# One load for the output weights, and their product with ga made for all batches ahead of the loop

### What does this kernel compute?

```python
def step(carry, qkv):
    ...
    return ((s, z), qs / (qz + 1e-06))
...
values = values.transpose(1, 0, 2, 3).reshape(B, S, D)   # column h*8 + m: head h, value m
return values @ Wo + bo
...
ga = (2 * (ga >= 0) - 1) * jnp.maximum(jnp.abs(ga), 0.25)
...
x = x + ga * _L0_attn_ref(h, ...)
```

### What does the change do?

The rows of `wo` are loaded in their own order (column h*8 + m of the values) by one DMA, where eight had put them in the order m*16 + h; VectorE therefore writes `val` with a stride of 8 elements (32 bytes). The product of the output weights with ga is made for all 8 batches by two VectorE operations of 128x512 in the setup, from PSUM, ahead of VectorE's `step(0, 2)`. ScalarE's two copies of ga to SBUF go, the products in the loop and their semaphore waits go, and TensorE waits once, ahead of `step(0, 3)`.

```diff
--- before.py
+++ after.py
@@ -114,14 +114,13 @@
 
         w_qkv = sa("w_qkv", [P, 3 * P])
         w_o = sa("w_o", [P, P])
-        w_o_ga = sa("w_o_ga", [P, P])
         cond_sb = sa("cond_sb", [B, D])
         condT = sa("condT", [P, 3, B])
         spread = sa("spread", [B, B, P])
         modT = sa("modT", [P, 6, B])
         mod1 = sa("mod1", [P, 2])
         mod2 = sa("mod2", [P, 2])
-        ga_bc = sa("ga_bc", [P, B * D])
+        wo_ga = sa("wo_ga", [P, B * D])
         g_raw = sa("g_raw", [B, D])
         g_sgn = sa("g_sgn", [B, D])
         g8 = sa("g8", [B, D])
@@ -290,8 +289,7 @@
             for k, (w, b_) in enumerate(((wq, bq), (wk, bk), (wv, bv))):
                 load(w_qkv[:, ts(k, P)], w, w_loaded)
                 load(bias_row[0:1, ts(k, P)], b_.rearrange("(a n) -> a n", a=1), w_loaded)
-            for m in range(HD):
-                load(w_o[m * HEADS:(m + 1) * HEADS, :], wo.rearrange("(h m) n -> m h n", m=HD)[m], w_loaded)
+            load(w_o[:], wo, w_loaded)
             load(bo_8[:], bo.rearrange("(a n) -> a n", a=1).to_broadcast([B, P]), w_loaded)
 
             load(raw_r[:], gate_w, w2_loaded)
@@ -522,9 +520,8 @@
                     pe.wait_ge(s["valT_done"], m + 1)
                     if valid(n):
                         pe.wait_ge(s["qT_done"], n + 1)
-                    pe.wait_ge(s["woga_done"], b5 + 1)
                     mm(ps_q[:, 256:384], ones_b[:], gabo_parts[:, ts(b5, D)], start=True, stop=False)
-                    mm(ps_q[:, 256:384], valT[:, c5 % 2, :], w_o_ga[:], start=False, stop=False)
+                    mm(ps_q[:, 256:384], valT[:, c5 % 2, :], wo_ga[:, ts(b5, D)], start=False, stop=False)
                     mm(ps_q[:, 256:384], ident[:], x_all[:, ts(m, P)], start=False, stop=True)\
                         .then_inc(s["y_done"], 1)
 
@@ -565,7 +562,7 @@
                     last.then_inc(s["inter_done"], 1)
 
             step(0, 0)
-            pe.wait_ge(w_loaded, 128 + 16 * (HD - 1))
+            pe.wait_ge(w_loaded, 128)
             pe.wait_ge(s["dve_const"], 1)
             pe.wait_ge(s["setup_dve"], 9)
             step(0, 1)
@@ -588,6 +585,7 @@
             step(0, 2)
             pe.wait_ge(s["setup_act"], 5)
             pe.wait_ge(s["setup_dve"], 16)
+            pe.wait_ge(s["woga_done"], 2)
             pe.wait_ge(s["dve_const"], 3)
             for c in range(3, CPB):
                 if c == 5:
@@ -831,10 +829,7 @@
             A(dw[:, UNITS - 1, :], ps_i[:, 2 * P:3 * P], ACT.Copy)
             A(dw_hi[:, UNITS - 1, :], ps_i[:, 2 * P:3 * P], ACT.Copy)
             A(rwT[:], ps_i[:, 384:384 + E], ACT.Copy).then_inc(s["setup_act"], 1)
-            A(dw[:, 0:UNITS - 1, :].rearrange("p u d -> p (u d)"), ps_c[2][:], ACT.Copy)
-            act.wait_ge(s["setup_pe"], 5)
-            A(ga_bc[:, 0:512], ps_q[:], ACT.Copy)
-            A(ga_bc[:, 512:1024], ps_s[:], ACT.Copy).then_inc(s["setup_act"], 1)
+            A(dw[:, 0:UNITS - 1, :].rearrange("p u d -> p (u d)"), ps_c[2][:], ACT.Copy).then_inc(s["setup_act"], 1)
             for c in range(2, CPB):
                 step(0, c)
             with act.Fori(1, B) as b:
@@ -992,15 +987,9 @@
                 if valid(v):
                     dve.wait_ge(s["rec_done"], v + 1)
                     wait_count(dve, "valT_ps", v - 1)
-                    V.tensor_tensor(val[:, c4 % 2, :].rearrange("p (m h) -> p m h", m=HD), num[:, 0:HD, :],
+                    V.tensor_tensor(val[:, c4 % 2, :].rearrange("p (h m) -> p m h", m=HD), num[:, 0:HD, :],
                                     rec.rearrange("p (o h) -> p o h", o=1).broadcast_to([P, HD, HEADS]),
                                     ALU.mult).then_inc(s["norm_done"], 1)
-
-                def next_w_o_ga():
-
-                    if valid(m) and c5 == CPB - 1 and (is_reg or b < B):
-                        dve.wait_ge(s["y_done"], m + 1)
-                        V.tensor_tensor(w_o_ga[:], w_o[:], ga_bc[:, ts(b, D)], ALU.mult).then_inc(s["woga_done"], 1)
 
                 def sum_over_d():
                     if not valid(n):
@@ -1014,7 +1003,6 @@
 
                 pairs = c % 2 == 0 and (is_reg or no <= NCH + 4)
                 sum_over_d()
-                next_w_o_ga()
                 if pairs:
 
                     lo, hi = pair_cols(b, c)
@@ -1043,7 +1031,7 @@
             dve.wait_ge(s["setup_dve"], 2)
             V.tensor_tensor(condT[:, 2, :], ps_t[:, 0:B], condT[:, 1, :], ALU.mult).then_inc(s["setup_dve"], 1)
 
-            dve.wait_ge(w_loaded, 128 + 16 * (HD - 1))
+            dve.wait_ge(w_loaded, 128)
             V.tensor_scalar(bias_row[0:1, 0:2 * P], bias_row[0:1, 0:2 * P], 1.0, None, ALU.add)\
                 .then_inc(s["setup_dve"], 1)
             dve.wait_ge(s["setup_dve"], 4)
@@ -1088,12 +1076,16 @@
                         last = V.tensor_tensor(lo[:, UNITS - 1, :], ps_i[:, ts(k, P)],
                                                hi[:, UNITS - 1, :].bitcast(F32), ALU.subtract)
                     last.then_inc(s["setup_dve"], 1)
+                    dve.wait_ge(s["setup_pe"], 5)
+                    for half, bank_ in enumerate((ps_q, ps_s)):
+                        V.tensor_tensor(wo_ga[:, ts(half, 512)].rearrange("p (b d) -> p b d", d=D),
+                                        bank_[:].rearrange("p (b d) -> p b d", d=D),
+                                        w_o[:].rearrange("p (o d) -> p o d", o=1).broadcast_to([P, 4, D]),
+                                        ALU.mult).then_inc(s["woga_done"], 1)
                 if c == 3:
                     dve.wait_ge(s["const_all"], 1)
                     V.tensor_tensor(dw_lo[:, UNITS - 1, :], dw[:, UNITS - 1, :], dw_hi[:, UNITS - 1, :].bitcast(F32),
                                     ALU.subtract).then_inc(s["dwlo_done"], 1)
-                    dve.wait_ge(s["setup_act"], 5)
-                    V.tensor_tensor(w_o_ga[:], w_o[:], ga_bc[:, 0:D], ALU.mult).then_inc(s["woga_done"], 1)
                 if c == 6:
                     dve.wait_ge(x_loaded[1], 16)
                 step(0, c)
```

### Where does the old version spend its time?

One profiled execution on the slowest core, in us unless ns is written; L12 is line 12 of the kernel. 1 busy time (PEld: TensorE's weight loads), 2 busy tenths in 40 slices (PEclk: granted clock), 3 DMA queues, 4 the chain that ended last, 5 costly groups with the idle time before them and its releaser, 6 DMA issues.

```text
span 549.8 us, 12013 instructions
## 1 busy us (share of the span) xinstructions
PE 509.8 (93%) x2639; PEld 379.9 (69%) x2655; DVE 436.2 (79%) x1061; ACT 354.1 (64%) x995; POOL 241.9 (44%) x349
## 2 busy tenths in 40 slices
PE   2699999999999999999999975599999999999996
PEld 1567777777777777777777754377777777777774
DVE  5789999998999999999989997856666665666654
ACT  1536777777777777777777755355556565656653
POOL 4456777777787787777786852100000000000000
PEclk9989999999999999999999995889999999999999
DMA  5900011000000000000000101001000000100001
GB/s 143 282 2 2 2 39 39 30 8 38 38 3 35 38 38 0 38 38 38 0 38 38 41 16 61 1 0 40 20 19 19 19 19 19 38 19 19 19 20 38
DMA packets 25000, 18.65 MB, mean 34 GB/s; under 512 B 2427, under 2 KB 20758, under 8 KB 24982
## 3 DMA queue, kind: packets, MB, share of 16 engines
q1 hardware_dynamic: 24982, 18.44, 10.9%
HBM read 5.85 MB, written 4.19 MB: 18 GB/s over the span
## 4 chain that ended last, share of the span: by engine, by line
PE 72%; issue 8%; DVE 8%; POOL 5%; ACT 3%; SPq 1%; DVEq 1%; POOLq 0%; DMA 0%; ACTq 0%
PE ps_c L504 14%; PE ps_a L464 5%; POOL kv L381 3%; PE ps_q L614 2%; PE ps_i L614 2%; PE ps_s L644 2%; PE ps_a L463 2%; PE ps_i L563 2%; PE ps_c L644 2%; PE ps_q L615 2%; PE ps_t L614 2%; PE ps_t L616 2%; PE ps_a L614 2%; PE ps_q L616 2%; PE ps_t L615 2%
## 5 line engine op out<-in xcount | busy, mean ns | idle before, releaser
L504 PE MATMUL ps_c<-kv,tri 128*128 128x384 f32 (+1 forms) x384 | 129.6, 457 | 0.0
L381 POOL TENSOR_TENSOR kv<-qk,v_aug 128x1024 f32<-128x1024 f32 x64 | 126.1, 1971 | 3.2 <-DVE qk L953 3.2
L961 DVE TENSOR_TENSOR prod<-ps_c,qk 128x384 f32<-128x384 f32 x192 | 98.5, 540 | 1.7 <-PE ps_c L504 1.0
L1207 DVE TENSOR_TENSOR hid_lo<-hid,hid_hi 128x512 fp32r<-128x512 f32 x78 | 54.0, 693 | 44.5 <-ACT hid_hi L865 43.5
L1010 DVE TENSOR_REDUCE red<-prod 128x144 f32<-128x1152 f32 x64 | 86.0, 1344 | 0.0
L504 PEld LDWEIGHTS ps_c<-kv,tri 128*128 128x128 f32 x384 | 64.4, 193 | 29.2 <-issue 10.7
L865 ACT ACTIVATE hid_hi<-hid 128x512 fp32r<-128x512 f32 x80 | 50.5, 632 | 48.0 <-DVE hid L1193 44.8
L464 PE MATMUL ps_a<-w_qkv,hT 128*128 128x384 f32 x128 | 53.1, 497 | 0.0
L953 DVE SCALAR_TENSOR_TENSOR qk<-e_qk,ps_a 128x256 f32<-128x256 f32 x64 | 26.8, 418 | 22.2 <-ACT e_qk L756 19.3
L742 ACT ACTIVATE xn<-x_all,nmr,rstd 128x128 f32 (+1 forms) x64 | 31.6, 493 | 18.4 <-POOL nmr L367 18.4
L1193 DVE TENSOR_TENSOR hid<-silu_g,ps_i 128x512 f32<-128x512 f32 x40 | 27.5, 687 | 17.7 <-PE ps_i L616 16.9
(11 more groups left out here) (228 smaller groups left out, 1346.7 us busy)
## 6 DMA issues: line engine op xcount, KB each, us to landing
x_all<-in_L_attn_x_dram SPq DMA_DIRECT2D x8, 512.0 KB, 7.3
h_hi<-hi_w SPq DMA_DIRECT2D x16, 256.0 KB, 2.3
h_lo<-lo_w SPq DMA_DIRECT2D x16, 256.0 KB, 2.4
out_dram<-x_all SPq DMA_DIRECT2D x16, 256.0 KB, 2.3
wmod_sb<-in_L_wmod_dram SPq DMA_DIRECT2D x1, 384.0 KB
raw_g<-L_ffn_expert_gate_w_dram SPq DMA_DIRECT2D x1, 256.0 KB
raw_u<-n_L_ffn_expert_up_w_dram SPq DMA_DIRECT2D x1, 256.0 KB
raw_d<-L_ffn_expert_down_w_dram SPq DMA_DIRECT2D x1, 256.0 KB
```

Source lines behind the costliest of these rows:

```text
L381: nc.gpsimd.tensor_tensor(kv[:, c2 % 2, :].rearrange("p (m h d) -> p m h d", h=HEADS, m=HD), k_b.broadcast_to(shape), v_b.broadcast_to(shape),
L504: last = mm(ps_c[k][:, 0:w], tri[:], kv[:, c3 % 2, k * BANKW:k * BANKW + w], start=True, stop=True)
L961: V.tensor_tensor(prod[:, cols].rearrange("p (m x) -> p m x", x=P), ps_c[k][:, 0:BANKW].rearrange("p (m x) -> p m x", x=P), qk[:, c3 % 4, ...
L1207: V.tensor_tensor(hid_lo[:, j % 2, :], hid[:, j % 2, :], hid_hi[:, j % 2, :].bitcast(F32), ALU.subtract).then_inc(s["lo_done"], 1)
```

### What were the times without the change?

| what | value |
|---|---|
| device time, median of 3 runs (lowest to highest) | 548.29 us (547.78 to 551.37) |
| the profiled execution: its own time, its span | 551.5 us, 549.8 us |
| TensorE busy | 509.8 us (93%) |
| VectorE busy | 436.2 us (79%) |
| ScalarE busy | 354.1 us (64%) |
| GpSimd busy | 241.9 us (44%) |
| `w_o_ga` products in the loop (L1003), 7 | 1505 to 1514 ns each |
| the `w_o_ga` product of batch 0 (L1096), 1 | 277 ns |
| copies to `ga_bc` (L836, L837) | 685 and 698 ns |
| `val` (L995), 64, median | 272 ns |
| loads of `w_o`, 8 issues, median | 420 ns each |

### What did the forecast say?

The prediction took TensorE to set the pace ahead of the router, with VectorE having little slack. Its terms, -7.0, -1.6, +1.2 and +1.0 us, sum to -6.4 us, giving 542.0 us, range 537.5 to 546.5 us.

### Did it help?

The edit saved 1.0% of the run time.

The changed kernel takes 543.86 us (median of 4 runs, 542.65 to 544.86); the kernel before, in 4 runs, 549.83 us (547.78 to 551.94). The medians lie 6.0 us apart. The ratio on record is 0.9899, with a 95% interval of 0.9859 to 0.9938: 1.0% faster. The two profiled executions are 551.5 and 542.65 us, spans of 549.8 and 540.9 us: they lie 8.9 us apart, more than the medians, and the experiments show where most of that comes from.

A forecast was written before the change was run, and what follows sets the result against it.

The forecast's parts named there:

- over 1%: Whole kernel: the case that the changed kernel is faster by over 1%, chance 0.62.
- within 1%: Whole kernel: the case that the time stays within 1% of the kernel before, chance 0.33.
- loop term: Loop ahead of the router: removing seven `w_o_ga` products from VectorE saves 1.0 us per batch, -7.0 us.
- start term: Setup: seven issues of 0.42 us leave the queue ahead of the `bo` load, -1.6 us.
- only the 1.66 us of idle [...] can be won: Setup: of about 3 us of issues removed, only VectorE's idle before line 1047 counts, -1.6 us.
- two wide products: Setup: they precede VectorE's `qk` of chunk 1, at 0.69 us with some overlap, delaying TensorE's next step, +1.2 us.
- strided `val`: Loop: VectorE's strided write is dearer by perhaps 0.1 us, on the chain in about ten steps, +1.0 us.
- strongest way to the other side: Dearer `val` lands on the path in all 64 steps, +7.7 us, and the start wins nothing: 550 us.

### Why was the prediction right, and where its terms were off?

The forecast was 542.0 us, 537.5 to 546.5, most likely faster by over 1%; the kernel takes 543.86 us against 549.83 us, 1.0% faster. The ratio of 0.9899 (0.9859 to 0.9938) lies on the border, so that "over 1%" and "within 1%" are not told apart.

**The main cause was the one forecast: the product of the output weights with ga left VectorE in the loop.** Once per batch that product lengthened one TensorE step from 4.49 to 5.37 us. Putting a product of the same form back at the same place, read by nobody and with no waits between engines, made that step 5.38 us again in all seven batches and the stretch from the last step of batch 0 to the last step of batch 7 6.0 us longer; the kernel then took 548.32 us. Making the product ahead, with the loads left as they were, shortened that stretch by 5.5 us and the kernel to 546.33 us, beside 551.3 us for the kernel before.

**The loop term was somewhat too large.** The forecast said 1.0 us per batch, -7.0 us; it is 0.88 us once per batch, of which the next two steps give back 0.05 and 0.07 us, 5.4 us in all. The forecast took the whole excess of one step, and measured that step from a first matmul on TensorE's timeline to a start on the chain of waits (5.52 us; between first matmuls it is 5.35 to 5.37 us). It overlooked that the next two steps had been 4.60 and 4.92 us in the wake of the late one, and are 4.65 and 4.99 us without it.

**The start term failed at "only the 1.66 us of idle [...] can be won".** Seven issues of loads fewer, the forecast said, save only the time that VectorE had stood idle for the last small load (the output bias), -1.6 us. VectorE did stop waiting for the last small load: its bias work begins at 7.62 instead of 9.57 us. But the block behind it, the bias split, also became shorter, 3.74 instead of 5.16 us. The timelines suggest why, though no run tested it by itself: the same single-row copy took 0.35 us at 9.8 us, and 1.07 to 1.12 us at about 12 us, where GpSimd fills a constant of 8x1024. In the changed kernel a later VectorE operation meets that instead (1.11 us where it had taken 0.21 us), and TensorE's first step starts before it has ended. The forecast moved a block of work as if its length were fixed. With eight loads put back into the changed kernel the first step began 3.7 us later; with the one load alone in the kernel before, 3.2 and 3.8 us earlier in two profiles. The term was worth about twice the 1.6 us forecast, as far as the first steps go.

**The two wide products cost about what was forecast at the step they delay, but the step behind it was left out.** They take 1.2 us of VectorE ahead of TensorE's step (0, 2), as forecast, and the step that waits lengthened by 0.5 to 1.3 us: it is 2.66 to 3.04 us in the four profiles without the products and 3.57 to 3.93 us in the four with them. The next step then took 5.58 to 5.69 us at a mean granted clock of 0.70 or 0.71 in all four with the products; in the others it took 4.00 and 4.01 us at 1.00, or 6.67 and 6.72 us at 0.59. No term of the forecast had this.

**The strided `val` costs the path nothing**, where 1.0 us was forecast. That its price could be read off ScalarE's strided write (+0.12 us) was right: 378 instead of 272 ns. But with the loads and the stride changed and the product left in the loop, the loop took 260.76 us, exactly as in the kernel before; VectorE's 0.1 us of each step fits into its slack. With that the strongest way to the other side, 0.1 us on the path in all 64 steps, fell too.

**Why the traces lie 8.9 us and the times only 6.0 us apart.** In the first profile of the kernel before, one step of the setup took 6.67 us at a mean granted clock of 0.59, so in part at the lower of TensorE's two levels, 1.2 and 2.4 GHz; in a second profile of the same program it took 4.00 us at the full 2.4 GHz, and the program began its first step within 0.03 us of the first time. Against that second profile, the changed kernel's span is 6.6 us shorter: 1.1 us up to the last step of batch 0, 5.5 us in the loop, 0.1 us behind it. There the 3.6 us won at the first two steps shrink to 1.1 us: 0.9 us go to the wide products and 1.6 us to the step behind them, 5.61 us at 0.71 against 4.00 us at 1.00. The Trainium skill (TensorE: Matmul & The Clock Gate, section What's actually happening) says that the engine runs at one of these two levels according to how busy it has lately been, and that the point of change differs between runs of one kernel; the profiles agree, 4.00 against 6.67 us. How much of the load's 3 to 4 us at the start survives in the median depends on this; it was not separated further.

**That the sum came so near is partly luck.** The forecast's terms add up to -6.4 us, and the medians differ by 6.0 us. The measured terms are -5.4 us for the loop, -3.6 us at the first step, +1.2 us for the products and nothing for the stride, -7.8 us together. So the forecast gave the loop 1.6 us too much, the start 2.0 us too little, and the stride a price of 1.0 us that was not there. The step behind the wide products, of which it said nothing, brings the sum down in runs like those profiled.

### What carries over to other kernels?

Where one engine sets the pace and another has little slack, look for work that the second does once in a while: the average step hides it, a list of step starts shows it at once. Small loads queued ahead of a semaphore that the first work waits for delay it by their issues: here eight pieces of 8 KB took 0.46 us each on the queue, and one load of the same 64 KB took 0.34 us. Work that is moved earlier meets other work beside it, so its length need not come along. What follows the moved work belongs in the sum too. Before a difference of one or two per cent is read off two profiles, profile the same kernel twice.

### What did the hardware show that was not expected?

VectorE's product of two SBUF tiles of 128x128 took 277 ns in the setup, where it began after GpSimd's `kv` product had ended, and 1505 to 1517 ns in the loop, in the kernel before, in the kernel with the one load alone and with the unread product. In the kernel before all seven began 0.60 to 0.61 us after the start of a GpSimd `kv` product and ended 0.14 to 0.16 us after its end: VectorE's operation waits out GpSimd's. The Trainium skill (SBUF — State Buffer, section Who interferes with whom) states that a VectorE instruction with two SBUF inputs contends with a GpSimd instruction that reads SBUF, that the shared ports are an exclusive lock, and that the order of issue decides who blocks; the trace agrees, 1.51 us where 0.28 us were needed. Whether an operand in PSUM would have avoided it inside the loop was not tried.

The granted clock in one short stretch of the setup differed between two executions of one program, 0.59 and 1.00, and the stretch with it by 2.7 us; the two spans lie 2.3 us apart (549.8 and 547.5 us). The kernel before spreads over 5.3 us in 23 runs (547.54 to 552.8 us); that this stretch makes the spread is not shown.
